# One-hots without weights, made a group ahead, and weighted gathered rows in two graph attention passes

### Which function is being tuned?

```python
def gat_conv(x, src, dst, W, a_src, a_dst, b, n_nodes):
    h = x @ W
    alpha_src = h @ a_src
    alpha_dst = h @ a_dst
    e = jax.nn.leaky_relu(alpha_src[src] + alpha_dst[dst], NEG_SLOPE)
    m = jax.ops.segment_max(e, dst, num_segments=n_nodes)
    ex = jnp.exp(e - m[dst])
    s = jax.ops.segment_sum(ex, dst, num_segments=n_nodes)
    alpha = ex / (s[dst] + EPS)
    out = jax.ops.segment_sum(alpha[:, None] * h[src], dst, num_segments=n_nodes)
    return out + b
...
h = jax.nn.relu(gat_conv(x, src, dst, W1, a_src1, a_dst1, b1, n_nodes))
return gat_conv(h, src, dst, W2, a_src2, a_dst2, b2, n_nodes)
```

### Which lines change?

ScalarE makes plain one-hots (weight one) for the group ahead, in three group buffers instead of four quad buffers: four distances of 128x128 as before, and then one Relu over all 512 columns of the quad, without weights. VectorE's pick multiplies this one-hot by the score window, both in SBUF, and a reduction of the 512 columns of a quad gives its four scores; the ramp in PSUM goes. The softmax weight is multiplied into the gathered rows by VectorE, one instruction per quad (4 x 66 columns), and TensorE waits for that product where it waited for the weighted one-hot. The tile of negated weights and its instruction go.

```diff
-                    def pick(c, k, slot, at):
-                        return nc.vector.scalar_tensor_tensor(
-                            picked[:, k % 2, :], iota_ps, local[:, ds(c, 1)], acc[:, 1, ds(at, P)],
-                            ALU.is_equal, ALU.mult, accum_out=dst_score[slot][:, k:k + 1])
...
+                    def pick(q, k, at):
+                        g, j = q // QUADS, q % QUADS
+                        if k == 0:
+                            dve.wait_ge(hot_ready, q + 1)
+                        last = nc.vector.tensor_tensor(picked[q % 2][:, k, :], hot[g % SLOTS][:, j * QUAD + k, :], acc[:, 1, ds(at, P)], ALU.mult)
+                        if k == QUAD - 1:
+                            last.then_inc(pick_ready, 1)
+                    def sum_picked(q):
+                        g, j = q // QUADS, q % QUADS
+                        dve.wait_ge(pick_ready, q + 1)
+                        nc.vector.tensor_reduce(dst_score[g % SLOTS][:, j * QUAD:(j + 1) * QUAD], picked[q % 2][:], axis=AX.X, op=ALU.add
+                                                ).then_inc(dst_picked, 1)
...
+                    def weigh(g, j):
+                        rows = gathers.of(g)[:, j * QUAD:(j + 1) * QUAD, :]
+                        dve.wait_ge(sm.weights_ready, g + 1)
+                        nc.vector.tensor_tensor(rows, rows, spread(weight[g % SLOTS][:, j * QUAD:(j + 1) * QUAD], [1, QUAD], [0, ROW1]),
+                                                ALU.mult).then_inc(weighed, 1)
...
+                            if sums and k in (2, 6, 10):
+                                weigh(g - 1, (k + 2) // QUAD)
+                            if scores and k == G - 1:
+                                weigh(g, 0)
...
-                                    nc.vector.scalar_tensor_tensor(minus[slot][:], sm.edge_weights(), -1.0, twice, ALU.mult, ALU.mult)
...
-                    def one_hot(g, slot, j):
-                        wait(act, summed, (g - 1) * QUADS + (j + 1))
+                    def one_hots(q):
...
+                        wait(act, summed, q - SLOTS * QUADS + 1)
                         for n in range(QUAD):
-                            last = nc.scalar.activation(hot[j][:, n, :], iota, ACT.Abs, bias=local[:, ds(g * G + (j * QUAD + n), 1)], scale=-1.0)
+                            last = nc.scalar.activation(hot[g % SLOTS][:, j * QUAD + n, :], iota, ACT.Abs, bias=local[:, ds(q * QUAD + n, 1)], scale=-1.0)
                         last.then_inc(distance, 1)
-                        act.wait_ge(distance, g * QUADS + (j + 1))
-                        if j == 0:
-                            act.wait_ge(sm.weights_ready, g + 1)
-                        for n in range(QUAD):
-                            k = j * QUAD + n
-                            last = nc.scalar.activation(hot[j][:, n, :], hot[j][:, n, :], ACT.Relu,
-                                                        bias=weight[slot][:, k:k + 1], scale=minus[slot][:, k:k + 1])
-                        last.then_inc(hot_ready, 1)
+                        act.wait_ge(distance, q + 1)
+                        out_ = hot[g % SLOTS][:, j * QUAD:(j + 1) * QUAD, :]
+                        nc.scalar.activation(out_, out_, ACT.Relu, bias=1.0, scale=-1.0).then_inc(hot_ready, 1)
...
-                                    pe.wait_ge(hot_ready, g * QUADS + (j - QUADS + 1))
+                                    pe.wait_ge(weighed, (g - 1) * QUADS + (j + 1))
```

More of the change, by code:

```diff
@@ L1269, in edges_gat @@
             dst_score = [sbuf(ctx, f"dst_score{n}", [P, G]) for n in range(SLOTS)]
-            picked = sbuf(ctx, "picked", [P, 2, P])
+            picked = [sbuf(ctx, f"picked{n}", [P, QUAD, P]) for n in range(2)]
             raw_score = sbuf(ctx, "raw_score", [P, G])
-            minus = [sbuf(ctx, f"minus{n}", [P, G]) for n in range(SLOTS)]
-            hot = [sbuf(ctx, f"hot{j}", [P, QUAD, P]) for j in range(QUADS)]
+            hot = [sbuf(ctx, f"hot{n}", [P, G, P]) for n in range(SLOTS)]
             pad_weight = sbuf(ctx, "pad_weight", [1, EP - E])
@@ L1276, in edges_gat @@
             window = psum(ctx, "window", [P, QUADS, QUAD, P])
-            iota_ps = psum(ctx, "iota_ps", [P, BANK])[:, 0:P]
             half = sbuf(ctx, "half", [P, 1])
@@ L1281, in edges_gat @@
             copies_ready = sem(ctx, "copies_ready")
-            first, steps = sem(ctx, "first"), sem(ctx, "steps")
-            distance, hot_ready, summed, added = (sem(ctx, n) for n in ("distance", "hot_ready", "summed", "added"))
+            steps = sem(ctx, "steps")
+            distance, hot_ready, pick_ready, dst_picked, weighed, summed, added = (
+                sem(ctx, n) for n in ("distance", "hot_ready", "pick_ready", "dst_picked", "weighed", "summed", "added"))
             AFTER = {1: "score", 3: "last", 5: "running", 7: "shift", 11: "scales", 14: "weights"}
@@ L1322, in _, with pick_first @@
                     dve.wait_ge(copies_ready, 2)
-                    def pick(c, k, slot, at):
-                        return nc.vector.scalar_tensor_tensor(
-                            picked[:, k % 2, :], iota_ps, local[:, ds(c, 1)], acc[:, 1, ds(at, P)],
-                            ALU.is_equal, ALU.mult, accum_out=dst_score[slot][:, k:k + 1])
[L1330 to L1339, removed]
+                    def pick(q, k, at):
[10 more added lines that the diff above has]
+                                                ).then_inc(dst_picked, 1)
+                    def pick_first(quads):
+                        for q in quads:
+                            at = load_bases(base, q * QUAD, QUAD, DVE_ONLY)
+                            for k in range(QUAD):
+                                pick(q, k, at[k])
+                            sum_picked(q)
+                    def weigh(g, j):
[3 more added lines that the diff above has]
+                                                ALU.mult).then_inc(weighed, 1)
                     def add(g, slot, k, at):
@@ L1351, in body @@
                     def body(g, slot, scores=True, sums=True):
-                        behind = (slot + 1) % SLOTS
                         if scores:
@@ L1359, in body @@
                                 at = load_bases(base, adding[0] * G + adding[2], QUAD, DVE_ONLY)
[L1360 to L1363, removed]
+                            if scores and sums:
+                                q = (g + 1) * QUADS + k // QUAD
+                                if k % QUAD == 0:
+                                    if (g >= 2 or k) and q - 1 < NG * QUADS:
+                                        sum_picked(q - 1)
+                                if g < NG - 1:
+                                    if k % QUAD == 0:
+                                        ahead = load_bases(base, q * QUAD, QUAD, DVE_ONLY)
+                                    pick(q, k % QUAD, ahead[k % QUAD])
+                            if sums and k in (2, 6, 10):
+                                weigh(g - 1, (k + 2) // QUAD)
+                            if scores and k == G - 1:
+                                weigh(g, 0)
                             if adds:
@@ L1370, in body @@
                                         gathers.landed(dve, g, j)
+                                    dve.wait_ge(dst_picked, (g + 1) * QUADS)
                                     chain.link(nc.vector.tensor_tensor(raw_score[:], gathers.of(g)[:, :, HID], dst_score[slot][:], ALU.add))
@@ L1383, in body @@
                                     nc.vector.tensor_tensor(weight[slot][:], sm.edge_weights(), twice, ALU.mult)
-                                    nc.vector.scalar_tensor_tensor(minus[slot][:], sm.edge_weights(), -1.0, twice, ALU.mult, ALU.mult)
                                     nc.vector.tensor_copy(sm.rescale[slot][:], sm.chunk_scales()).then_inc(sm.weights_ready, 1)
                     dve.wait_ge(dst_scores_in, 16)
-                    pick_first(0, 0)
-                    pick_first(G, 1)
+                    pick_first(range(2 * QUADS))
                     groups_loop(dve, lambda g, slot: body(g, slot, sums=not (isinstance(g, int) and g == 0)))
@@ L1397, in _ @@
                 def _(act):
-                    nc.scalar.activation(iota_ps, iota, ACT.Copy)
                     act.wait_ge(half_set, 1)
@@ L1404, in _ @@
                     nc.scalar.activation(copies[:], copies[:], ACT.Copy, bias=1.5, scale=0.5).then_inc(copies_ready, 1)
-                    def one_hot(g, slot, j):
-                        wait(act, summed, (g - 1) * QUADS + (j + 1))
+                    def one_hots(q):
+                        g, j = q // QUADS, q % QUADS
+                        if q >= NG * QUADS:
+                            return
+                        wait(act, summed, q - SLOTS * QUADS + 1)
                         for n in range(QUAD):
-                            last = nc.scalar.activation(hot[j][:, n, :], iota, ACT.Abs, bias=local[:, ds(g * G + (j * QUAD + n), 1)], scale=-1.0)
```

(21 more changed lines are left out.)

### What does the profiler show before the change?

The page is one execution under the profiler, slowest core; times in us unless marked ns, Lnnn a source line. Parts: engine busy times, 40 slices in busy tenths (PEclk is TensorE's granted clock), DMA queues, the critical chain, the costliest instruction groups (busy, mean ns, idle before and its releaser), DMA issues. The chain is left out here.

```text
span 13276.9 us, 156644 instructions
## 1 busy us (share of the span) xinstructions
PE 7572.6 (57%) x35154; PEld 5551.3 (42%) x35154; DVE 6568.7 (49%) x24798; ACT 5906.8 (44%) x15606; POOL 8115.5 (61%) x8534
## 2 busy tenths in 40 slices
PE   3343344433343336566667779677788865555555
PEld 3333333323333336566666665455555542222223
DVE  4555555545555555566666667333334353333333
ACT  3555555445555555444444446344444443333333
POOL 5666666566666664566666643666666646666665
PEclk8555555555555557899999989666766676666666
DMA  4111111121111114444444433222322331111112
GB/s 87 27 28 27 28 27 28 35 48 28 28 27 27 28 28 131 126 136 135 135 135 135 136 108 101 85 91 91 94 91 92 93 92 46 47 47 47 47 47 58
DMA packets 760296, 944.32 MB, mean 71 GB/s; under 512 B 265792, under 2 KB 549264, under 8 KB 744635
## 3 DMA queue, kind: packets, MB, share of 16 engines
q0 software_dynamic: 292336, 548.21, 17.0%
q1 hardware_dynamic: 467036, 386.09, 9.8%
HBM read 860.14 MB, written 88.72 MB: 71 GB/s over the span
## 5 line engine op out<-in xcount | busy, mean ns | idle before, releaser
L1247 POOL DMA_INDIRECT rows<-table,src_idx x3322 | 3135.9, 944 | 1728.0 <-issue 938.6
L1443 PE MATMUL window<-hot,rows 128*66 128x128 f32 x6656 | 1675.3, 425 | 1419.6 <-ACT hot L1418 714.7
L1247 POOL DMA_INDIRECT rows<-kv_rows,src_idx x1661 | 1570.1, 945 | 996.3 <-issue 392.4
L1247 POOL DMA_INDIRECT rows<-zs_rows,src_idx x1661 | 1567.1, 943 | 840.9 <-issue 475.2
L1247 POOL DMA_INDIRECT rows<-h_rows,src_idx x1661 | 1567.0, 943 | 816.7 <-issue 488.1
L1443 PEld LDWEIGHTS window<-hot,rows 128*66 128x66 f32 x6656 | 1288.0, 225 | 1569.0 <-ACT hot L1418 774.2
L1418 ACT ACTIVATE hot<-hot,weight,minus 128x128 f32<-128x128 f32 x3328 | 1369.8, 482 | 802.0 <-DVE rescale L1385 397.6
L1348 DVE SCALAR_TENSOR_TENSOR acc<-acc,rescale,window 66x128 f32 x3328 | 1130.7, 340 | 1150.9 <-remote 875.7
L1326 DVE SCALAR_TENSOR_TENSOR picked<-iota_ps,local,acc 128x128 f32<-128x128 f32 x3328 | 1138.5, 342 | 481.5 <-issue 418.0
L2480 PE MATMUL window<-hot,rows 128*128 128x128 f32 x3328 | 725.6, 346 | 1018.9 <-issue 878.7
L2450 DVE TENSOR_TENSOR acc<-acc,window 128x128 f32 x1664 | 479.2, 288 | 1616.1 <-remote 1304.8
(11 more groups left out here) (229 smaller groups left out, 14557.2 us busy)
## 6 DMA issues: line engine op xcount, KB each, us to landing
q_win<-q_rows SPq DMA_DIRECT2D x1664, 64.0 KB
start<-start_row SPq DMA_DIRECT2D x104, 1024.0 KB
rows<-table,src_idx POOLq DMA_INDIRECT x3322
rows<-kv_rows,src_idx POOLq DMA_INDIRECT x1661
rows<-zs_rows,src_idx POOLq DMA_INDIRECT x1661
rows<-h_rows,src_idx POOLq DMA_INDIRECT x1661
seg_start<-start_row SPq DMA_DIRECT2D x208, 64.0 KB
acc<-dst_row SPq DMA_DIRECT2D x10, 1250.0 KB, 6.0
```

Source lines behind the costliest of these rows:

```text
L1247: pool.indirect_dma_start(out=self.rows[slot][:, k, :], out_offset=None, in_=table[:, :], in_offset=bass.IndirectOffsetOnAxis(ap=src_idx[: ...
L1443: last = nc.tensor.matmul(window[0:ROW1, j, k % QUAD, :], gathers.of(g - 1)[:, k, :], hot[j][:, k % QUAD, :], start=True, stop=True)
```

### How long did it take before?

| What | Value |
|---|---|
| Timed, median of 3 runs | 11400.83 us |
| Profiled execution, span | 13276.9 us |
| Gathers in attention passes (two), transformer, maximum, mean | 3322, 1661, 1661, 1661 |
| Busy, whole span: PE, DVE, ACT, POOL | 7572.6, 6568.7, 5906.8, 8115.5 us |

### What was expected?

GpSimd's gathers were taken to bound the attention passes at 20.0 us a group, with VectorE's 18.4 us below; about 10 us gained from the timed 11400.83 us gave 11390 us, range 11340 to 11590 us.

### Faster or slower?

The edit cost 2.2% of the run time.

The change makes the kernel slower: 11654.74 us (median of 4 runs) against 11402.53 us for the kernel before in the same runs, a ratio of 1.0224 with a 95% interval of 1.0209 to 1.0238, or 252 us. The profiled execution after has a span of 11650.7 us. Waits are compared with that one. The gathers' busy time is compared with the first profile's, 3135.9 us in the attention passes; in the second it was 3144.2 us, with the gathers of all passes 2 to 5 ns longer.

What follows compares the result with a forecast made beforehand.

Steps and rivals of the forecast that it cites:

- GpSimd's gathers bound these passes: Attention passes: 0.94 us a gather plus 0.31 us of issue, 20.0 us a group of 16, set the pace.
- the idle time called remote: GpSimd's idle time in the attention profile, 418.8 us in 1000 us; claimed nearly gone in a timed run.
- The change touches no gather: GpSimd in the attention passes: gathers stay at 1.25 us each with issue, 20.0 us a group.
- VectorE rises from 12.0 to 15.4 us of work a group: Attention groups: picks save about 1.0 us, four reductions add 2.7 us and four products 1.7 us.
- The 3 us of issue: VectorE's issue per attention group, bringing its 15.4 us of work to 18.4 us, under GpSimd's 20.0 us.
- The strongest way to be slower: VectorE keeps part of its stalls, takes 21.5 us a group, adding some 310 us over 208 groups; no separate chance.
- the start and the tail of the passes: Ring's start and last group's tail in each pass, with rare waits for sums: about 10 us to gain.
- The chance of slower: Whole kernel slower by over 0.2%: 0.34, against 0.40 for within 0.2% and 0.26 for faster.

Runs made afterwards that it cites:

- the second: The kernel before the change, unchanged, profiled once more for a trace without the idle time called remote; 11425.07 us in one run, beside its 11419.89 us median.

### Why was the prediction wrong?

**The main cause.** The new picks read both tensor inputs from SBUF, the one-hot and the score window, where the old picks read the ramp from PSUM. That lengthens the gathers on GpSimd beside whose start such an instruction runs, and with them all gathers of the attention passes from 944 to 1023 ns in the mean. GpSimd's gathers set the pace of these passes: 3322 times 79 ns are 262 us, against 252 us measured. With the picks' one-hot replaced by a ramp in PSUM and every instruction of the change kept, the kernel took 11414.42 us beside 11419.89 us of the kernel before, with gathers of 945 ns. The place of an operand matters by itself, too: the old picks took 11398.44 us with their ramp in PSUM and 11430.3 us with the same ramp in SBUF. The attention gathers account for every run, within 10 us:

| Kernel | Gathers, busy us (mean ns) | Above the 3135.9 us of before | Time less the kernel before, us |
|---|---|---|---|
| after the change | 3397.8 (1023) | 261.9 | +252.2 |
| with the weights in PSUM | 3306.2 (995) | 170.3 | +162.4 |
| with the old picks | 3142.5 (946) | 6.6 | -2.7 |
| with both | 3137.4 (944) | 1.5 | -7.0 |
| with the picks' one-hot replaced by a ramp in PSUM | 3138.9 (945) | 3.0 | -5.5 |
| the old kernel, ramp in SBUF | 3168.0 (954) | 32.1 | +31.9 |

The Trainium skill (SBUF — State Buffer, section "Who interferes with whom") says that a VectorE instruction with two SBUF inputs contends with a GpSimd instruction that reads SBUF, as its second input comes through a read interface that both share. By that rule, the trace agrees: these gathers take their indices from an SBUF tile, and they are 1023 ns long beside such picks and 945 ns beside the same picks with one input in PSUM. The same section infers that a plain product of two tensors doesn't stall the making of descriptors; for these gathers the measurement decides, and they are held up.

Point by point:

- *GpSimd's gathers bound these passes, at 1.25 us each and 20.0 us a group, and the idle time called remote is nearly gone in a timed run.* Right. A second profile of the old kernel has 11423.2 us, 946 ns a gather with 0.30 us of issue, and no other idle time of GpSimd within a pass but 6.0 us.
- *The change touches no gather.* This is the step that failed. It is true of the instructions, and the sum then kept 0.94 us a gather, 1.25 us with its issue and 20.0 us a group, as fixed prices. The gather rose by 79 ns in the mean, by 0.9 us for a single one (1.84 us beside two picks and a product), because of what VectorE read at that moment, and the group to 21.25 us.
- *VectorE rises from 12.0 to 15.4 us of work a group and stays under GpSimd's 20.0 us.* Right in substance: 14.4 us (679.91 us over 47.1 groups), with 280 ns for a pick, 683 ns for a reduction and 422 ns for a product where 0.28, 0.68 and 0.42 us were estimated. The 3 us of issue on top of that were too many: VectorE had 6.2 us a group to spare, 992.2 us of waiting for rows in 1000 to 4500 us.
- *The strongest way to be slower is that VectorE passes GpSimd's pace, for 11710 us.* The side was right and the mechanism wrong, so that its time came near the measured one by chance. VectorE was not late; the engine that set the pace was slowed.
- *About 10 us are to be gained at the start and the tail of the passes.* The old picks with the weights in PSUM came to 7.0 us under the kernel before, 0.9993 with an interval of 0.9984 to 1.0003: not told from nothing.
- *11390 us, within 11340 to 11590 us.* The 11654.74 us lie above the range. The chance of slower, 0.34, was smaller than that of no change, 0.40.

The theory that the runs tested, that a VectorE instruction with both tensor inputs in SBUF holds up a gather that starts at that moment, was itself wrong in its sizes. In the trace of the kernel after, the very long gathers seemed to belong to the products of weights and rows, so the products were expected to cost 50 to 210 us without the new picks. With the old picks they cost nothing that the time shows (11395.72 us); with the new picks they add 94 us (11654.7 against 11560.8 us with the weights in PSUM). The traces say how. In the kernel after, 151 gathers have a pick across their start and a product 0.1 to 0.35 us behind it, and take 1.80 us in the mean; with the weights in PSUM 176 such gathers take 1.04 us. With the picks reading PSUM and the weights in SBUF, 213 gathers with a product 0.1 to 0.35 us behind their start take 0.95 us. So a product that comes so late adds to the hold of a pick and makes hardly any by itself.

### What carries over to other kernels?

Where GpSimd's indirect gathers set the pace, look at the operands of VectorE's instructions that run beside them: a plain product of two SBUF tiles took VectorE no longer than one with an operand in PSUM (280 against 279 ns), but it can hold up a gather on whose start it falls. One operand in PSUM avoided it here, as the copy of the ramp in the old kernel did. An engine with slack is not free to use if its instructions can hold up the engine that has none; compare the mean duration of the pacing engine's instruction before and after, and not only its waits.

### What did the runs show that was not expected?

- The form of the instruction matters beside the place of its operands. Sixteen picks a group with two SBUF inputs cost 162 us as plain products of 280 ns and 32 us as comparisons that multiply and accumulate, 342 ns each. In the trace of the latter, a pick that starts 0.02 us before a gather, or 0.14 us after its start, leaves it at 0.94 us, while in the kernel after a plain product 0.02 us after the start went with 1.12 us. Over the whole traces, of gathers with one such pick within 0.5 us of their start: where it starts 0.15 to 0.05 us ahead of the gather, both forms hold it over 0.96 us (16 of 19 for the plain product, 38 of 39 for the comparison); where it starts between 0.05 us ahead and 0.1 us behind, the plain product does so in 342 of 372 cases and the comparison in 44 of 217. Why is open; it was not tested.
- The products alone cost little because few fall on a gather's start, and not because they do no harm there. With the old picks 40 of the 3322 gathers have a product that starts between 0.25 us before and 0.1 us after their start; they take 1.13 us in the mean, which makes up the 6.6 us that these gathers are above the kernel before. With the weights in PSUM as well, 37 gathers have such a product and take 0.94 us. From the timelines, with the old picks, first the weights in SBUF and then in PSUM:

```profile
2439.24 1.26 POOL L1247 DMA_INDIRECT rows<-table,src_idx  x1 [0.30 <-issue]
...
2439.25 0.41 DVE L1346 TENSOR_TENSOR rows<-rows,weight 128x264 f32<-128x264 f32 x1
```

```profile
2439.30 0.94 POOL L1247 DMA_INDIRECT rows<-table,src_idx  x1 [0.30 <-issue]
...
2439.31 0.41 DVE L1347 TENSOR_TENSOR rows<-rows,weight_ps 128x264 f32<-128x264 f32 x1
```

How many products meet a start is a matter of timing that no run set on purpose, so the small cost of the products alone is in part luck.
